# A two-layer attention and feed-forward kernel: queries of both layers redistributed, the second layer's packed to 128 rows

### Which function is being tuned?

```python
def xattn(hidden_q, kv_c, Wq, w_kc_q, w_kc_kv, W_qr, W_kr, Wo):   # of layernorm(x)
    q_hk = (hidden_q @ Wq.T).reshape(b, s, 16, 128)
    q_big = einsum('bshk,hkq->bshq', q_hk, w_kc_q)                # q = 192
    q_big = apply_rope(q_big)                                     # second layer only
    kv_r = apply_rope(kv_c)
    q_r = einsum('bshq,hqr->bhsr', q_big, W_qr)                   # r = 64
    k_r = einsum('bld,hdr->bhlr', kv_r, W_kr)
    attn = softmax(einsum('bhsr,bhlr->bhsl', q_r, k_r))
    ctx_c = einsum('bhsl,bld->bhsd', attn, kv_r)
    return einsum('bhsd,hkd->bshk', ctx_c, w_kc_kv).reshape(b, s, 2048) @ Wo.T

# feed-forward of layer 0: bitlinear weights and activations
weight_quant = clip(round(w * s), -1, 1) / s,  s = 1 / clip(mean(abs(w)), 1e-5)
h = silu(bitlinear(x, w1)) * bitlinear(x, w2);  x = x + bitlinear(h, w3)
# feed-forward of layer 1: eight experts, two chosen for each token, and a shared one
```

### What does the change do?

First layer's query stage: the copies from q1 to q2 go from VectorE to GpSimd. The sum of the weights' absolute values over partitions is a matmul with a matrix of ones instead of GpSimd's reduction, the scaling of the weights is done by ScalarE, and VectorE's three passes over each ternary weight become two. Key sums and differences are both made by VectorE, one pair ahead of each attention and the other three in its first step; GpSimd made the differences before. In the second layer, four heads' 192 rows each (two halves of 96 for each head) are packed into three tiles of 128 rows, so that 32 units of 96 rows become 24 units of 128; each four heads' output comes as two banks with two heads each. The rotation table is held for both kinds of tile (128 rows by 2 by 4 by 256), rot_t has four buffers, and the merged weights of this stage are laid out for the tiles, with zeros filled in by one matmul a group.

The diff, cut to its core:

```diff
-KEY_SUMS_AT = [(0, 1), (0, 4), (1, 1)]
+KEY_PAIRS_AT = [4, 5, 8, 9, 11, 12]
...
+HG = H // 4
+PT = 3
+UNITS = HG * TH * PT
+PAIR_OUTS = HG * TH * 2
+TABLE_OF = (0, 1, 0)
+A2_COLS = 6 * D
...
-        a_w1 = [r_w[0:DH, 4096 + 2048 * n:6144 + 2048 * n].bitcast(BF16).rearrange("p (h a d) -> p h a d", h=H, a=2)
-                for n in range(2)]
+        a_w1 = [r_w[:, 4096 + 1536 * n:5632 + 1536 * n].bitcast(BF16).rearrange("p (g c) -> p g c", c=A2_COLS) for n in range(2)]
...
-        wqc = r_ctx[:, 0:6144].bitcast(BF16).rearrange("p (h a c q) -> p a c h q", h=H, a=2, c=CC)
+        wqc = r_ctx[:, 0:6144].bitcast(BF16).rearrange("p (g a c n q) -> p g a c n q", g=HG, a=2, c=CC, n=2)
...
+        qrot = pr[:, :, :].rearrange("p a q -> p (a q)").rearrange("p (m k s) -> p m k s", m=2, k=4)
+        rot_t = [m.rearrange("p (k t) -> p k t", k=4) for m in (
+            r_w[:, 0:2048], r_w[:, 2048:4096], r_w[:, 7168:9216], r_ctx[:, 6144:8192])]
+        def rot_parts(u, a):
+            return rot_t[u % 4][:, 2 * a + 1, :].bitcast(BF16).rearrange("p (b t) -> p b t", b=2)
+        def completes(u):
+            return {0: None, 1: 2 * (u // PT), 2: 2 * (u // PT) + 1}[u % PT]
...
+        def gates_under(h):
+            return -(-2 * CC * 4 * DQ * (h // 4 + 1) // 2 // FF0)
+        def packed(h, part, src):
+            src = src[:, 0:2 * DQ].rearrange("p (c n q) -> p c n q", c=CC, n=2)
+            dst = wqc[:, h // 4, part]
+            pieces = {0: [(0, 0, DH)], 1: [(DH, 0, DH)], 2: [(2 * DH, 32, D), (2 * P + DH, 0, 32)], 3: [(2 * P, 0, DH)]}
+            return [(dst[:, :, :, at:at + n], src[:, :, :, lo:lo + n]) for at, lo, n in pieces[h % 4]]
...
+        MEAN_AT = [6, 8, 10]
+        TOTAL_AT = 13
+        SCALE_AT = [15, 18, 21]
+        TERNARY_AT = [17, 18, 20, 21, 23, 24]
...
-            pool.wait_ge(w_abs, 3)
-            done(nc.gpsimd.partition_all_reduce(wsc[:, 1, 0:3], wsc[:, 0, 0:3], P, bass.bass_isa.ReduceOp.add))
-            nc.gpsimd.tensor_scalar(wsc[:, 2, 0:3], wsc[:, 1, 0:3], 1.0 / (C * FF0), 1e-5,
-                                    ALU.mult, ALU.max).then_inc(w_sum, 1)
-            def key_differences(l):
-                pool.wait_ge(q_mm[l], H * TH)
-                for b in range(BATCH):
-                    one, other = halves(b)
-                    nc.gpsimd.tensor_tensor(k_dif[:, b * PK:b * PK + PK], one, other, ALU.subtract).then_inc(kd_set[l], 1)
+            for n in range(H * TH):
+                pool.wait_ge(q_high[0], n + 1)
+                nc.gpsimd.tensor_copy(query_cols(q2, n // TH, n % TH)[0:D],
+                                      query_cols(q1, n // TH, n % TH)[0:D]).then_inc(q_copy[0], 1)
 
             def exponentials_low(l):
...
-            for n in range(H * TH):
+                nc.gpsimd.tensor_tensor(low, rot_t[n % 4][:, 2 * a, :], high, ALU.subtract).then_inc(q_rot_low[a], 1)
+            for n in range(UNITS):
                 pool.wait_ge(q_prod, 2 * n + 1)
-                nc.gpsimd.tensor_tensor(rot_t[n % 3][:, 0, :], rot_t[n % 3][:, 0, :], rot_t[n % 3][:, 1, :],
+                nc.gpsimd.tensor_tensor(rot_t[n % 4][:, 0, :], rot_t[n % 4][:, 0, :], rot_t[n % 4][:, 1, :],
                                         ALU.add).then_inc(q_sum[0], 1)
                 if n >= 1:
                     rotated_low(n - 1, 1)
                 rotated_low(n, 0)
-            rotated_low(H * TH - 1, 1)
-            key_differences(1)
+            rotated_low(UNITS - 1, 1)
             exponentials_low(1)
...
+                    act.wait_ge(h_q, gates_under(g))
+                    pieces = packed(g, 0, src)
+                    for dst, src in pieces[:-1]:
+                        nc.scalar.activation(dst, src, ACT.Copy)
+                    dst, src = pieces[-1]
...
+                    if n in SCALE_AT:
+                        w = SCALE_AT.index(n)
+                        act.wait_ge(w_scale, 1)
+                        nc.scalar.activation(w_f[w], w_f[w], ACT.Copy, scale=wsc[:, 3, w:w + 1]).then_inc(w_scaled, 1)
 
             def queries1():
...
+                def output(m):
+                    act.wait_ge(q_mm[1], m + 1)
+                    h, th = 4 * (m // 2 // TH) + 2 * (m % 2), m // 2 % TH
+                    even, odd = (bank(4 + m % 4)[n * D:n * D + D, :].rearrange("p (b s) -> p b s", b=2) for n in range(2))
+                    nc.scalar.activation(query_cols(q1, h, th)[0:D], even, ACT.Copy)
+                    nc.scalar.activation(query_cols(q2, h, th)[0:D], even, ACT.Copy).then_inc(q_copy[1], 1)
+                    nc.scalar.activation(query_cols(q1, h + 1, th)[D:P], odd, ACT.Copy)
+                    nc.scalar.activation(query_cols(q1, h + 1, th)[0:D], odd, ACT.Copy)
+                    nc.scalar.activation(query_cols(q2, h + 1, th)[0:D], odd, ACT.Copy).then_inc(q_copy[1], 1)
+                for u in range(UNITS + 3):
+                    if u >= 3 and completes(u - 3) is not None:
+                        output(completes(u - 3))
+                    if u < UNITS:
                         for a in range(2):
 
-                            act.wait_ge(q_sum[a], n + 1)
-                            nc.scalar.activation(rot_parts(n, a)[:, 0, :], rot_t[n % 3][:, 2 * a, :],
+                            act.wait_ge(q_sum[a], u + 1)
+                            nc.scalar.activation(rot_parts(u, a)[:, 0, :], rot_t[u % 4][:, 2 * a, :],
                                                  ACT.Copy).then_inc(q_rot_high[a], 1)
...
-                            last = pe.matmul(out[0:DH, at:at + P], qrT[:, 2 * g + j, a * DH:a * DH + DH],
-                                             twice(krT[l][:, 2 * g + j, :]), start=True, stop=True)
+                    h, half = 4 * (g // 2), g % 2
+                    pe.matmul(out[:, 0:A2_COLS], identb[:, :], zeros[:, :], start=True, stop=False, skip_group_check=True)
+                    blocks = [(0, 0, DH, 0), (1, 0, 32, DH), (1, 32, D, 0), (2, 32, D, D), (2, 0, 32, DH), (3, 0, DH, 0)]
+                    for n, (j, lo, rows, to) in enumerate(blocks):
+                        last = pe.matmul(out[to:to + rows, n * D:n * D + D],
+                                         qrT[:, h + j, half * DH + lo:half * DH + lo + rows], krT[l][:, h + j, :],
+                                         start=False, stop=True, skip_group_check=True)
...
+                    if n == TOTAL_AT:
+                        pe.wait_ge(w_abs, 3)
+                        pe.wait_ge(const_set, 6)
+                        pe.matmul(bank(0)[:, 0:3], ones[:, :], wsc[:, 0, 0:3], start=True, stop=True).then_inc(w_total, 1)
...
+                def output(m):
+                    q, out = m // 2, bank(4 + m % 4)
+                    if m >= 4:
+                        pe.wait_ge(q_low[1], 2 * (m - 3))
+                        pe.wait_ge(q_copy[1], 2 * (m - 3))
+                    g = q // TH
                     for a in range(2):
...
+                        w_high, w_low = (w[:, 2 * g + a, :] for w in a_w1)
+                        wide, narrow = (PT * q, PT * q + 1) if m % 2 == 0 else (PT * q + 2, PT * q + 1)
+                        for u, at, to, n in ((wide, (m % 2) * 4 * D, 0, P),
+                                             (narrow, 2 * D + (m % 2) * D, (1 - m % 2) * D, D)):
+                            parts = rot_parts(u, a)
+                            first, end = a == 0 and u == wide, a == 1 and u == narrow
+                            pe.wait_ge(q_rot_high[a], u + 1)
+                            pe.matmul(out[to:to + n, :], w_high[:, at:at + n], parts[:, 0, :], start=first, stop=False,
+                                      skip_group_check=True)
+                            pe.matmul(out[to:to + n, :], w_low[:, at:at + n], parts[:, 0, :], start=False, stop=False,
+                                      skip_group_check=True)
+                            pe.wait_ge(q_rot_low[a], u + 1)
+                            last = pe.matmul(out[to:to + n, :], w_high[:, at:at + n], parts[:, 1, :], start=False,
+                                             stop=end, skip_group_check=True)
                     last.then_inc(q_mm[1], 1)
 
-                for n in range(H * TH):
-                    h, th = n // TH, n % TH
-                    if n >= 2:
-                        pe.wait_ge(q_prod, 2 * n - 2)
+                for u in range(UNITS):
+                    q, tile = u // PT, u % PT
+                    g, th = q // TH, q % TH
+                    if u >= 2:
+                        pe.wait_ge(q_prod, 2 * u - 2)
                     for a in range(2):
-                        last = three_products(bank(2 * (n % 2) + a)[0:DH, :],
-                                              [wqc[:, p, :, h, a * DH:a * DH + DH] for p in range(2)], th)
+                        last = three_products(bank(2 * (u % 2) + a),
+                                              [wqc[:, g, p, :, a, tile * P:tile * P + P] for p in range(2)], th)
                     last.then_inc(q_big, 1)
```

(153 more changed lines are left out.)

30 lines of the change are left out of this document (4 added, 26 removed).

### What does the profiler show before the change?

One profiled execution on the slowest core, in us unless ns is written; L12 is line 12 of the kernel. 1 busy time (PEld: TensorE's weight loads), 2 busy tenths in 40 slices (PEclk: granted clock), 3 DMA queues, 4 the chain that ended last, 5 costly groups with the idle time before them and its releaser, 6 DMA issues.

```text
span 1499.3 us, 47422 instructions
## 1 busy us (share of the span) xinstructions
PE 1382.6 (92%) x15599; PEld 893.7 (60%) x15842; DVE 966.2 (64%) x2718; ACT 1008.1 (67%) x1807; POOL 782.9 (52%) x708
## 2 busy tenths in 40 slices
PE   6996999999999999767999899999999999879998
PEld 6642666666666667545455366666666666755554
DVE  6469555555555554888999755555555555575565
ACT  2454888888888885464555788888888888641111
POOL 5001666666666665000999666666666667630000
PEclk9998999999999999889999899999999999989999
DMA  9020000000000003100000100000000000300000
GB/s 292 1 85 0 2 1 0 0 0 0 0 0 0 0 0 119 80 1 12 0 1 1 59 2 0 0 0 0 0 0 0 0 0 1 126 0 1 1 14 15
DMA packets 5857, 30.56 MB, mean 20 GB/s; under 512 B 841, under 2 KB 2889, under 8 KB 3625
## 3 DMA queue, kind: packets, MB, share of 16 engines
q1 hardware_dynamic: 5796, 29.70, 5.7%
HBM read 28.65 MB, written 1.05 MB: 20 GB/s over the span
## 4 chain that ended last, share of the span: by engine, by line
POOL 47%; issue 21%; PE 17%; DVE 10%; ACT 2%; POOLq 1%; DMA 1%; SPq 0%; DVEq 0%; ACTq 0%
POOL r_w L391 38%; POOL r_w L402 4%; PE psum L1039 2%; PE psum L1040 2%; POOL r_w L406 2%; POOL r_ctx L402 2%; PE psum L1038 2%; PE psum L1071 1%; DMA r_w<-in_kcos 1%; POOLq L390 1%; PE psum L1074 1%; PE psum L1073 1%; DVE pr L1148 1%; PE psum L730 1%; POOL r_ctx L406 1%
## 5 line engine op out<-in xcount | busy, mean ns | idle before, releaser
L391 POOL TENSOR_TENSOR r_w<-pr 128x512 bf16<-128x512 f32 x512 | 533.4, 1043 | 293.1 <-ACT pr L535 275.2
L535 ACT ACTIVATE pr<-psum 128x512 f32<-128x512 f32 x768 | 458.1, 597 | 90.9 <-PE psum L872 53.8
L893 PE MATMUL psum<-v,r_w 128*128 (+2 forms) x3328 | 379.5, 192 | 0.0
L889 PE MATMUL psum<-v,pr 128*128 (+1 forms) x3072 | 354.6, 193 | 2.3 <-DVE r_ctx L1201 1.3
L891 PE MATMUL psum<-v,pr 128*128 (+1 forms) x3072 | 350.4, 193 | 0.0
L889 PEld LDWEIGHTS psum<-v,pr 128*128 128x128 bf16 x3072 | 288.5, 97 | 91.7 <-issue 18.7
L872 PE MATMUL psum<-r_q,k 65*128 (+2 forms) x832 | 316.9, 381 | 20.0 <-issue 9.7
L891 PEld LDWEIGHTS psum<-v,pr 128*128 128x128 bf16 x3072 | 283.8, 97 | 76.8 <-issue 0.4
L893 PEld LDWEIGHTS psum<-v,r_w 128*128 128x128 bf16 (+1 forms) x3328 | 307.0, 98 | 0.0
L1171 DVE CUSTOM_DVE_ANT_0 r_w<-psum,r_w 128x401 bf16<-128x401 f32 x512 | 294.3, 577 | 0.0
L524 ACT ACTIVATE r_w<-psum 128x401 bf16<-128x401 f32 x512 | 259.3, 508 | 19.0 <-PE psum L846 11.0
(11 more groups left out here) (250 smaller groups left out, 2349.2 us busy)
## 6 DMA issues: line engine op xcount, KB each, us to landing
r_q<-in_wq SPq DMA_DIRECT2D x2, 2048.0 KB, 21.3
r_q<-in_kcq SPq DMA_DIRECT2D x2, 1536.0 KB, 21.0
r_w<-in_ff SPq DMA_DIRECT2D x3, 1024.0 KB, 8.4
r_q<-in_down SPq DMA_DIRECT2D x2, 1088.0 KB, 10.7
r_w<-in_gate SPq DMA_DIRECT2D x2, 1056.0 KB, 6.1
r_q<-in_up SPq DMA_DIRECT2D x2, 1056.0 KB, 6.7
r_ctx<-in_wo SPq DMA_DIRECT2D x1, 2048.0 KB, 31.6
r_q<-in_wo SPq DMA_DIRECT2D x1, 2048.0 KB, 12.4
```

What stands on the lines that cost most here:

```text
L391: nc.gpsimd.tensor_tensor(exp_low[0:rows, slot, :], exp_f[slot][0:rows], exp_high[slot][0:rows], ALU.subtract).then_inc(low_pool[l], 1)
L535: nc.scalar.activation(exp_f[SLOT_OF[t]][0:ROWS[t]], psum[0:ROWS[t], BANK_OF[t], :], ACT.Exp).then_inc(exp_done[l], 1)
L889: pe.matmul(psum[:, 4, at:at + V1], high, vt[:, 0:V1], start=t == 0 and j == 0, stop=False, skip_group_check=True)
L893: last = pe.matmul(psum[:, 4, at:at + V1], low, vt[:, 0:V1], start=False, stop=t == LT - 1, skip_group_check=True)
```

### How fast was the old version?

| | |
|---|---|
| median of 3 runs | 1512.6 us |
| lowest and highest | 1502.39, 1514.82 us |
| profiled execution, time | 1501.58 us |
| profiled execution, span | 1499.3 us |
| granted TensorE clock, mean | 0.975 |
| first layer's query products | from 80.4 us; first maximum product at 137.73 us |
| second layer's rotations and products | from about 709.6 us; first maximum product at 840.72 us |
| issue to landing of the rotation table (384 KB) | 3.0 us |

### Faster or slower?

New time over old: 0.9854, so faster.

The changed kernel took 1488.38 us (median of 6 runs, 1481.12 to 1498.37) against 1513.01 us before (6 runs, 1502.39 to 1515.12), a ratio of 0.9854, 95% interval 0.9812 to 0.9896: 1.5% faster. The two profiled executions, 1484.0 and 1499.3 us long, differ by 15.3 us.

The account below looks back on a forecast made before the run. It took VectorE to bound the first query stage, GpSimd and TensorE the second. Gains of 12.5 + 1.5 + 20.5 less 1.5 made 33 us off 1512.6: 1479 us, range 1465 to 1493.

Parts of the forecast that it names:

- The two bottlenecks: Query stages: VectorE sets the pace in the first layer's; GpSimd is full, 60.0 of 60 us, in the second's, as is TensorE.
- First layer's stage: First layer's query stage: copies and a third of the rounding leave VectorE, TensorE paces it; gain 12 to 13 us.
- Second layer's stage: Second layer's query stage: 24 units, three engines near 100 us, about 108 against 131 us; gain 20 to 21 us.
- slow case: Second query stage: packed outputs break the pipeline, 5.5 us a unit; with key pairs and lower clock 1520 us; slower, 0.02.
- The larger rotation table: Start of the second layer's query stage: the larger table comes perhaps 3 us later.
- Key operations: Prologues gain 1 to 2 us from three key sums fewer in each; second attention loses about 1 us to differences on VectorE.
- Split evictions and new weights: First feed-forward: split evictions may cost 1 us.

### Why was the prediction right in direction and range, and too large in its gain?

**Direction and total.** The prediction was 1479 us with a range of 1465 to 1493, 33 us off 1512.6; 1488.4 us were measured, 24.6 us off 1513.0. In the traces, from which the 33 us were worked out, the gain is 15.3 us, less than half. That the time fell into the range is in part luck: the 33 us were taken off a median of 1512.6 us, while the execution whose stages were read took 1501.6. The two bottlenecks that it read were the real ones and the change removed them, so the kernel is faster. The cause of the gain is that each query stage lost its slowest engine. In the first layer's, VectorE gave up copies and roundings and TensorE took over the pace: 58.2 to 48.6 us from first query product to first maximum product. In the second layer's, 24 units instead of 32 took GpSimd from 60.00 to 52.05 busy us in 60, TensorE set the pace, and the stage went from 132.8 to 121.2 us. Each half alone gained about half, as ratios to the kernel before: 0.9931 (0.9899 to 0.9963) with the first layer's part and the key operations, 0.9949 (0.9916 to 0.9982) with the packing alone. Which of the first layer's moves (copies, sum, scaling, two passes for three) brought how much was not tried.

**First layer's stage, forecast 12 to 13 us: right, a little too large.** It said that TensorE needs 41.4 us for its products and that start and end add 3. The changed kernel took 48.6 us, with 5.8 us at the lower granted clock, which the sum had left out; the kernel without the packing took 47.1 us, 2.7 of them at the lower clock. So 9.6 to 11 us were gained. The wait of the first maximum product did fall from 6.0 to 2.6 us, as it said.

**Second layer's stage, forecast 20 to 21 us: this term was mis-sized.** It sized TensorE at 480 matmuls of 0.216 us, 103.5 us, and the stage at 108 plus 3 us. From the first product to the first maximum product the stage took 121.2 us and gained 11.6. Three things, 11 us together, make up the missing 9 us; against them stand 3 us that it had set aside for the rotation table:

- TensorE's matmuls were 0.229 us apart (262 in 60 us, 278 before), 480 x 0.0132 = 6.3 us. Half of an output's matmuls now take 64 columns of weights, and at every change between 64 and 128 columns the next matmul comes after 0.31 instead of 0.216 us. With zero-padded weights of 128 columns for all, 277 matmuls fitted in 60 us and the stage was 3.9 us shorter to its last query product (112.5 against 116.4, with 3.2 us more at the lower clock), so TensorE did pace it and the changes of shape were the cost. The prediction counted matmuls and never looked at their shapes.
- The end. The last output now goes through five ScalarE copies and two VectorE subtractions in a row, which the prediction named only in its slow case. The first maximum product starts 4.8 us after the last query product instead of 2.4.
- The clock. The changed kernel's stage had 6.0 us at the lower granted clock, at its first products. The same stage had none in the changed kernel with the key operations moved ahead of the attentions, and took 113.9 instead of 116.4 us to its last query: 2.5 us, which is no property of the change (the kernel before had 1.9 us at the lower clock in that stage).

The larger rotation table, forecast as 3 us, cost nothing to be seen: it landed 4.7 us after its issue (3.0 before), at 705.15 us, while TensorE still made the first unit, and VectorE's first wait, until 707.85 us, was for TensorE.

**Key operations, forecast as 1 to 2 us gained and 1 lost: the loss was mis-sized.** The prologues gave 1.3 and 0.4 us, as forecast, but the attentions grew by 3.3 and 2.1 us. The prediction counted the sums taken out ahead of the attention, let them be free in the first attention's first step and put 1 us down for the second's. There four of the six took 0.91 to 2.34 us, beside GpSimd's subtractions, instead of 0.57 us where GpSimd is idle. They cost 1.7 and 1.8 us: that is how much longer the attentions were in the kernel with the first layer's part alone, which has the same key operations and had no lower clock there (437.6 and 438.0 us against 435.9 and 436.2). The rest, 1.6 and 0.3 us, went with the lower clock. With the pairs put ahead of the attentions, the second step fell from 14.97 to 13.49 us and the first prologue grew by 2.3 us, so their place hardly matters. That in either place they cost because VectorE makes them and not GpSimd was not tested by itself.

The Trainium skill, SBUF — State Buffer, section "SBUF: two separate sides", states that VectorE and GpSimd share a port pair as an exclusive lock which an operation of VectorE with two SBUF inputs needs, and that the loser blocks for the whole instruction. The trace agrees: where two of them met, one was longer, a key operation up to 2.34 us while GpSimd's subtraction kept its 1.03, or both in turn, 1.42 us beside two subtractions of 2.78 together instead of 2.08.

**Split evictions and new weights, forecast 1 us: too small.** The stretch from the end of the first attention to the second query stage took 125.0 us against 121.4; with packing alone 126.4, without packing 121.2. It was 122.9 us in a packed kernel that had 23.9 us at the lower clock there, where the changed kernel had 31.5 and the kernel before 27.3. So 1.5 to 5 us are the packing's, part of it clock; how much is the weights' own products and how much the evictions was not tried and stays open.

**What stays open in the total.** The traces differ by 15.3 us and the medians by 24.6. The kernel before took 1499 to 1502 us in 10 of 19 runs on one chip and 1505 to 1519 in the other 9, so a median moves by up to 9 us with the mix. Against the 1502.2 us of those 19 runs the changed kernel's 1488.4 are 13.8 us less. The section on the hardware shows one source of that size; no traces of the long runs show whether it is theirs.

### What carries over to other kernels?

Packing partly filled tiles buys what the engine that paced the stage loses in instructions, until the next engine sets the pace: read that one's pace from its count over a full stretch, and see whether the packed products keep one shape. If they must mix widths, pad the weights, as here, or order the products, which was not tried, so that they don't alternate. Work that is moved to an engine with idle time should be costed beside what the other engines do at that moment: an operation of 0.57 us was up to 2.34 us long in its new place.

### What did the runs show of the hardware?

**A change between 64 and 128 columns is not hidden.** Weight loads ran under the matmuls at no cost while all had 128 columns (277 in 60 us, the load itself about 100 ns), and after a change from 128 to 64 columns or back the next matmul came about 0.095 us late, close to the length of a load. Changes between 96 and 128 columns in the kernel before cost nothing one way and 0.01 us the other (278 in 60 us). Whether the 0.095 us are the load itself or something else at the change, the runs do not tell apart. The Trainium skill, TensorE: Matmul & The Clock Gate, section "Step-by-step: what each phase is for", states that the engine pulls a weight load ahead of running matmuls where it goes to the background buffer or to other row groups. The trace agrees at equal widths and between 96 and 128 columns; between 64 and 128 columns the next matmul was late all the same.

**Ten microseconds from the clock ahead of the first stage.** Stretches of the kernel with the first layer's change alone, then of the one with the packing alone (the granted clock is the third value from the end, 1.00 being 2.4 GHz and 0.50 being 1.2 GHz):

```profile
20.00:60.00 40.00, 36.60 (x183) 31.82 (x182) 28.73 (x29) 14.78 (x23) 14.73 (x10) 1.00 0.38 137
60.00:78.10 18.10, 17.38 (x124) 11.05 (x124) 6.25 (x15) 9.41 (x19) 0.00 (x0) 0.98 0.01 2
```

```profile
20.00:60.00 40.00, 33.24 (x156) 28.33 (x156) 29.39 (x31) 13.20 (x21) 14.89 (x10) 0.50 0.37 137
60.00:83.50 23.50, 23.50 (x106) 14.75 (x108) 5.45 (x12) 7.91 (x15) 0.00 (x0) 0.50 0.00 1
60.00:89.00 29.00, 28.29 (x134) 17.42 (x135) 6.81 (x16) 10.42 (x20) 0.00 (x0) 0.60 0.00 1
```

The 1.00 of the first line misleads. The same products in both kernels, from 28 to 40 us, then the same transpositions, from 61 to 69 us (the last but one value is the mean length in ns; of each pair the first line is the kernel with the first layer's change):

```profile
L724 PE MATMUL psum<-r_q 96*128 96x64 f32 x59 | 12.8, 421 | 0.0
L753 PE MATMUL psum<-r_q 96*128 96x64 f32 x54 | 11.7, 421 | 0.0
```

```profile
L776 PE MATMUL psum<-identb,v 128*64 128x128 bf16 x12 | 2.9, 243 | 0.0
L807 PE MATMUL psum<-identb,v 128*64 128x128 bf16 x8 | 2.5, 316 | 0.0
```

From 28 to 40 us the products were equally long, 421 ns, so TensorE ran at the lower clock in both executions, whatever the first line says. From 61 us they differ: 243 ns at 2.4 GHz in one and 316 ns at 1.2 GHz in the other, which kept the lower clock to about 83.5 us. The first query product came at 78.1 and at 89.0 us. Of the six profiled executions of this case, four had it at 78.1 to 79.5 us and two at 88.8 and 89.0, though all of them run the same products up to there; what decides it stays open. The changed kernel's trace says 0.54 from 20 to 60 us, and its first query product came at 78.1 us: it lost nothing against the kernel whose trace says 1.00. So mean granted clocks, 0.975 before the change and 0.958 after it, are not to be compared where the start of a trace is in them; the length of one and the same product tells the clock. A difference of 10 us between two whole executions of this kernel says nothing of a change; the stages have to be compared one by one.
